# One DRAM tensor for x and context, and an early power on GpSimd

## What was changed

The arrays x (2, 128, 512) and context (4, 128, 512) of a core become one tensor of shape (128, 6, 512), so that a partition's six rows of 2 KB lie behind one another in DRAM, 12 KB in all. There are still six loads of 256 KB, in the same order on the same queue, with 128 rows of 2 KB each; rows of one load now lie 12 KB apart, where they lay back to back. GpSimd writes one more constant, 4.0, and raises it to the power -0.5 ahead of its other work; nothing reads the result. The columns of `cols` allotted after the new pair move by two places.

```diff
-def gated_cross_block(nc, x, ctx_t, gates, w_gate, w_up, w_down, hadamard, identity, out):
-    T = x.shape[0]
-    D = x.shape[2]
+def gated_cross_block(nc, inputs, gates, w_gate, w_up, w_down, hadamard, identity, out):
+    D = inputs.shape[2]
     KB = D // P
+    T = inputs.shape[1] - KB
...
-        minus_half, silu_warm = col(T), col(1)
+        minus_half, silu_warm, pow_warm = col(T), col(1), col(2)
...
             for t in range(T):
-                sp.dma_start(x_sb[:, t, :], x[t]).then_inc(x_loaded[t], 16)
+                sp.dma_start(x_sb[:, t, :], inputs[:, t, :]).then_inc(x_loaded[t], 16)
             for k in range(KB):
-                sp.dma_start(tiles(ctx_sb[:, :], KB)[:, k, :], ctx_t[k]).then_inc(ctx_loaded[k], 16)
+                sp.dma_start(tiles(ctx_sb[:, :], KB)[:, k, :], inputs[:, T + k, :]).then_inc(ctx_loaded[k], 16)
...
             pool.memset(codes[:, :, 0:1], ROUND).then_inc(code0_made, 1)
+            pool.memset(pow_warm[:, 0:1], 4.0).then_inc(powers_made, 1)
+            pool.wait_ge(powers_made, 2)
+            pool.tensor_tensor(pow_warm[:, 1:2], pow_warm[:, 0:1], minus_half[:, 0:1], ALU.pow)
...
-        own = {"x": rows.reshape(T, P, D), "ctx_t": np.asarray(ctx_2048)[b].T.reshape(D // P, P, S)}
-        maps.append({f"{k}_dram": np.ascontiguousarray(a) for k, a in {**own, **shared}.items()})
+        own = np.concatenate([rows.reshape(T, P, D), np.asarray(ctx_2048)[b].T.reshape(D // P, P, S)]).transpose(1, 0, 2)
+        maps.append({f"{k}_dram": np.ascontiguousarray(a) for k, a in {"own": own, **shared}.items()})
```

More of the change, by code:

```diff
@@ L1349 @@
         rows = np.asarray(x)[b, half * T * P:(half + 1) * T * P]
-        own = {"x": rows.reshape(T, P, D), "ctx_t": np.asarray(ctx_2048)[b].T.reshape(D // P, P, S)}
-        maps.append({f"{k}_dram": np.ascontiguousarray(a) for k, a in {**own, **shared}.items()})
+        own = np.concatenate([rows.reshape(T, P, D), np.asarray(ctx_2048)[b].T.reshape(D // P, P, S)]).transpose(1, 0, 2)
+        maps.append({f"{k}_dram": np.ascontiguousarray(a) for k, a in {"own": own, **shared}.items()})
     nc = bacc.Bacc("TRN2", target_bir_lowering=False, num_devices=CORES)
-    order = ("x", "ctx_t", "gates", "w_gate", "w_up", "w_down", "hadamard", "identity")
+    order = ("own", "gates", "w_gate", "w_up", "w_down", "hadamard", "identity")
     args = [nc.dram_tensor(f"{k}_dram", maps[0][f"{k}_dram"].shape, F32, kind="ExternalInput").ap() for k in order]
```

## The computation

```python
def xattn(x, weight):                  # weight = the context of the batch element
    xq = quant_dequant_act_1x128(x)           # e4m3 codes, one scale per row and 128 columns
    wq = quant_dequant_weight_128x128(weight) # e4m3 codes, one scale per 128x128 block
    return einsum('emk,enk->emn', xq, wq)

def h_bitlinear(x, w):                 # fwht: normalised Walsh-Hadamard transform
    xq = act_quant(fwht(x))            # 127 / absmax of the row, rounded
    wq = weight_quant(w)               # -1, 0, 1 times mean(abs(w))
    return einsum('bsh,oh->bso', xq, wq)

def ffn(x, w_gate, w_up, w_down):
    gate, up = h_bitlinear(x, w_gate), h_bitlinear(x, w_up)
    return h_bitlinear(silu(gate) * up, w_down)

x = x + tanh(g_xattn) * xattn(layernorm(x), context)
x = x + tanh(g_ffn) * ffn(layernorm(x), w_gate, w_up, w_down)
```

## Baseline

| what | value |
|---|---|
| time, median of 3 runs | 94.46 us (94.44 to 94.62) |
| span of the profiled execution, slowest core | 88.8 us (the cores: 87.4 to 88.8) |
| busy, TensorE / VectorE / ScalarE / GpSimd | 73.6 / 70.9 / 70.0 / 36.6 us |
| x loads, issue to landing, median | 3.5 us |
| context loads, issue to landing, median | 6.9 us |
| read from HBM by the core | 14.29 MB |

### Profiler output for the unedited kernel

The page is one execution under the profiler, slowest core; times in us unless marked ns, Lnnn a source line. Parts: engine busy times, 40 slices in busy tenths (PEclk is TensorE's granted clock), DMA queues, the critical chain, the costliest instruction groups (busy, mean ns, idle before and its releaser), DMA issues.

```text
span 88.8 us, 1268 instructions; the slowest of 8 cores (87.4 to 88.8 us)
## 1 busy us (share of the span) xinstructions
PE 73.6 (83%) x376; PEld 51.4 (58%) x376; DVE 70.9 (80%) x157; ACT 70.0 (79%) x116; POOL 36.6 (41%) x58
## 2 busy tenths in 40 slices
PE   4993079999996999979999999968899999726850
PEld 4993078998433568844447986424768885223310
DVE  1044898699964999899999899999999979975530
ACT  1796786867999999889999999986599998066600
POOL 1002699923800999998012000295199500000000
PEclk9999955557999999999999999999999999999999
DMA  0969999999999999999991000000000000000303
GB/s 8 306 147 303 322 329 310 306 321 340 362 343 336 310 314 366 369 303 340 351 299 74 7 0 0 0 0 0 0 0 0 0 0 0 0 4 7 114 4 118
DMA packets 3465, 14.89 MB, mean 168 GB/s; under 512 B 386, under 2 KB 1154, under 8 KB 1922
## 3 DMA queue, kind: packets, MB, share of 16 engines
q1 hardware_dynamic: 3312, 14.75, 51.0%
q10 hardware_dynamic: 146, 0.07, 0.3%
HBM read 14.29 MB, written 0.52 MB: 167 GB/s over the span
## 4 chain that ended last, share of the span: by engine, by line
PE 38%; ACT 21%; DVE 19%; issue 14%; DMA 3%; POOL 1%; DVEq 1%; POOLq 0%; ACTq 0%
ACT ternary L442 9%; PE bank L1235 8%; PE bank L1101 5%; PE bank L1137 4%; PE bank L1138 4%; PE bank L1119 4%; PE bank L1097 4%; DVE raw L860 4%; DMA x_sb<-x_dram 3%; DVE cols L957 3%; ACT stage L521 3%; ACT ternary L447 2%; PE bank L1145 2%; PE bank L1222 2%; ACT hi L528 2%
## 5 line engine op out<-in xcount | busy, mean ns | idle before, releaser
L442 ACT ACTIVATE ternary<-raw 128x2048 bf16<-128x2048 f32 (+1 forms) x12 | 18.8, 1579 | 0.0
L1097 PE MATMUL bank<-ones 128*128 128x128 f32 x74 | 14.9, 367 | 1.3 <-DVE cam L665 1.3
L1179 PE MATMUL bank<-ternary,xqT 128*128 128x512 bf16 x64 | 15.1, 380 | 0.0
L1097 PEld LDWEIGHTS bank<-ones 128*128 128x128 f32 x74 | 14.0, 278 | 1.9 <-DVE cam L665 1.3
L367 POOL TENSOR_SCALAR ternary<-raw,cols 128x2048 int16<-128x2048 f32 (+1 forms) x5 | 9.5, 1912 | 7.8 <-DVE cols L760 7.8
L447 ACT ACTIVATE ternary<-raw,cols 128x2048 int16<-128x2048 f32 (+1 forms) x8 | 12.3, 1573 | 0.3 <-DVE cols L760 0.3
L1137 PE MATMUL bank<-had_w,hi 128*128 128x256 f32 (+1 forms) x32 | 11.0, 363 | 0.0
L372 POOL TENSOR_SCALAR ternary<-ternary 128x2048 bf16<-128x2048 int16 (+1 forms) x5 | 8.9, 1787 | 4.0 <-ACT ternary L447 3.9
L1138 PE MATMUL bank<-had_w,lo 128*128 128x256 f32 (+1 forms) x32 | 10.2, 338 | 0.0
L1179 PEld LDWEIGHTS bank<-ternary,xqT 128*128 128x128 bf16 x64 | 5.8, 99 | 6.8 <-ACT stage L521 0.5
L398 POOL TENSOR_TENSOR raw<-raw 128x512 f32<-128x512 f32 x3 | 4.0, 1369 | 9.9 <-DVE raw L860 9.9
(11 more groups left out here) (122 smaller groups left out, 149.7 us busy)
## 6 DMA issues: line engine op xcount, KB each, us to landing
raw<-w_gate_dram SPq DMA_DIRECT2D x4, 1024.0 KB, 14.3
raw<-w_up_dram SPq DMA_DIRECT2D x4, 1024.0 KB, 23.9
raw<-w_down_dram SPq DMA_DIRECT2D x4, 1024.0 KB, 33.0
ctx_sb<-ctx_t_dram SPq DMA_DIRECT2D x4, 256.0 KB, 6.9
x_sb<-x_dram SPq DMA_DIRECT2D x2, 256.0 KB, 3.5
out_dram<-x_sb SPq DMA_DIRECT2D x4, 128.0 KB, 1.9
ident<-identity_dram ACTq DMA_DIRECT2D x1, 64.0 KB, 3.2
had<-hadamard_dram SPq DMA_DIRECT2D x1, 64.0 KB, 7.2
```

Source lines behind the costliest of these rows:

```text
L442: act.activation(share(ternary, m, i), share(raw, m, i), ACT.Abs, accum_out=wpart[:, SHARES * m + i:SHARES * m + i + 1]).then_inc(summed[" ...
L1097: pe.matmul(bank[7][:, 0:P], ones[:, :], ones[:, :], start=True, stop=True)
L1179: last = pe.matmul(dst[:, :], xqT[:, k, P * t:P * (t + 1)], ternary[:, m, at:at + D], start=(k == 0), stop=(k == KB - 1))
```

## On the chip

The kernel needs nearly the same time, 0.5% more.

Twenty executions of each kernel gave a median of 94.36 us before (93.92 to 95.67) and 94.82 us after (94.2 to 95.47). The ratio is 1.005, with a 95% interval of 1.0033 to 1.0067: a small loss, clear of the noise.

What follows compares the result with a forecast made beforehand. The prediction took the first 12 us to be bound by a chain from x's landing through ScalarE, GpSimd's power and VectorE's scales, with a wait for context. It summed 94.46 - 0.1 = 94.4 us, range 93.7 to 95.0 us.

Steps and rivals of the forecast that it cites:

- the likeliest case: First 12 us: load landings shift by about 0.1 to 0.2 us, the sum is near zero, 94.46 - 0.1 = 94.4 us.
- the landings hardly shift: Six loads of x and context: same number, size, order and row length, so landings likely shift only 0.1 to 0.2 us.
- The term put at -0.1 us: Net effect on the whole time of slightly shifted x and context landings: 0.1 us off 94.46 us.
- shrink by half on its way: After the x scale: of at most 1.1 us saved by earlier context, half gets through later stages, where other chains join.
- The other side: First x tile and context block land some 0.6 us later, all reaching the end: 95.0 us; slower by over 0.2%: chance 0.30.
- The early power does nothing: GpSimd's idle 6.18 us: the added pair takes nothing off the path; any saving, up to 0.5 us, ends in context's wait.
- The predicted sum: Whole kernel: 94.46 us before, less 0.1 us for shifted landings, gives 94.4 us.

## Afterwards

### Why the prediction was wrong

The prediction was 94.4 us, as good as no change, with 93.7 to 95.0 us as its range. The measured 94.82 us lies in the range; the likeliest case, a sum near zero with a small gain (94.46 - 0.1), was wrong. The kernel became slower by 0.5% (1.0033 to 1.0067).

**The cause.** The loss comes from the joined layout of the inputs, the larger part of it from the 12 KB rows, and not from the early power. With the layout changed alone, the mean span of a core at a granted clock of 0.94 rose from 88.37 to 88.78 us (0.41 us more, 0.26 to 0.58); with the power alone it was 88.30 us; with both, 88.82 us. One joined tensor that keeps each 256 KB block back to back made 88.55 us. These are later runs, mostly at a granted clock of 0.94, while the 94.82 us were measured mostly at 0.80 to 0.83.

**The failed step: the landings hardly shift.** It was said that the loads keep their number, size and order, that the landings would shift by 0.1 to 0.2 us, and that the sum would be near zero. The term put at -0.1 us measured +0.46 us in the time, and the change repeated at the 0.94 clock cost 0.44 us of the mean span. There, with 12 KB rows, the earliest context load took 6.2 to 6.3 us from issue to landing, averaged over the cores, instead of 5.6 to 5.7 us. The latest of the four shifted less, from 7.1 to 7.4 us. The one traced execution of the changed kernel from the first comparison, at the lower clock, does not show the shift: 5.45 us for the earliest and 7.2 us for the latest. The Trainium skill, in "DMA: Bandwidth & Descriptors", section "Latency and other measured facts", reports HBM copies that are slower at row pitches of large powers of two, from 512 KiB on, and advises padding the pitch or laying tiles out contiguously. At the 12 KB of this case the runs point the way of the second advice: 88.55 us for blocks back to back against 88.80 us for rows.

**How a later load reaches the end.** VectorE works in program order, and the first context maximum stands ahead of the scale of x. In the kernel before, 4 of 8 cores waited there in the traced execution; with the 12 KB rows, 6 of 8 did in each of two traced executions at the 0.94 clock, and 1 of 8 in the one at the lower clock. The scale of x started at 8.71 us (rows alone) and 8.57 us (the change) on average over the cores, against 8.18 us before and 8.35 us with the power alone. Over 56 cores of seven traced executions at the higher clock, a straight line of the span against that start has a slope of 0.79 us per us (correlation 0.60; 0.49 to 1.02 when the cores are resampled), while against the start of the first sum over x it has 0.36 (correlation 0.22). The difference of the two pairs, 8.64 - 8.27 = 0.37 us, times 0.79 is 0.29 us of the 0.43 us lost (88.80 against 88.37 us). This sum rests on a correlation, and a rival fits these cores as well: against the landing of the last weight load the slope is 0.74 (correlation 0.65). That landing does not sort the layouts, though: 48.3 us before and 48.9 us with the power alone, 49.0 and 48.9 us with 12 KB rows, 49.45 us for one tensor in blocks. When the first context maximum was moved behind both scales, so that no x scale could wait for context, 12 KB rows still cost 0.26 us (0.07 to 0.46) against the same move in the old layout. That is what the rows cost without the wait. So the wait is a likely path for a part of the loss, up to some 0.3 us by the sum above, but that share is argued and not measured; the rest has a path that was not found.

**The delay was expected to shrink by half on its way.** That estimate, made for a gain of up to 1.1 us, was not tested by itself: the slope of 0.79 over 56 cores hints at more, but its interval begins at 0.49.

**The other side was named.** The strongest way to a slower kernel was put as slower reads over a wider stretch of DRAM, with both x and context 0.6 us late and 95.0 us in the end. At the 0.94 clock the kernel went this way for context, whose earliest load was later by 0.6 us, but not clearly for x: the first sum over it started at 4.27 and 4.29 us with 12 KB rows against 4.06 and 4.17 us without, and at 3.97 us with x alone in rows.

**The early power does nothing, as forecast.** It ran at about 1 us, in GpSimd's idle time, took 0.56 us, and left the later powers at 0.55 us; the span moved by -0.07 us (-0.24 to 0.09).

**The profile before was of another clock than the time.** The predicted sum mixed a time of 94.46 us with rows of an execution of some 90.6 us. The sign was in the page: the time was 5.7 us longer than the span, where 1.8 us is what executions of these kernels show. It did not cause the miss, but it made the profiles before and after look 4.4 us apart for a loss of 0.46 us.

**What stays open.** The first comparison ran mostly at the lower clock, and the one traced execution of the changed kernel there showed a context wait on 1 core of 8 only, with the scale of x at 8.12 us against 8.18 us before. The later landing of context was traced in later runs alone, mostly at the higher clock; in one of them, with 12 KB rows and the first context maximum moved, two cores at a clock of 0.80 showed it too (6.5 and 6.3 us for the earliest), so the clock does not explain why the first comparison's execution lacks it. The size of the first loss is open too. The slowest core's time depends on how many cores are at the lower clock: in a later set of 23 executions the unchanged kernel took 94.32 us (median of 9) with two cores there, and 94.99 us (median of 5) with four or six. In the first comparison the changed kernel had six or eight cores there, and for the unchanged one the number is not on record; if it had fewer, part or all of the 0.46 us comes from that. Whether x's rows or context's cost more was not settled by time: 0.17 us (-0.05 to 0.38) and 0.34 us (0.03 to 0.67). Nor is it known why joining the tensors in blocks cost 0.17 us (0.04 to 0.30).

### What to carry to other kernels

An unchanged number, size and order of loads is no proof of an unchanged time: where the data lie in DRAM belongs to the change. Here a layout that gives a partition one long row, still read in six pieces, cost 0.41 us. Look for a wait on a load that stands, in program order, ahead of work that doesn't need it, and count on how many cores it binds; but taking it out can cost more than it saves, as the move did here (0.40 us in the old layout, and 88.97 against 88.78 us with 12 KB rows), since work that later steps needed came later. When the metric is the slowest of eight cores and the cores run at two clocks, compare cores of one clock. And before rows are added to a time, compare the span with the time: if the difference isn't the usual one, the profile shows an execution of another clock.

### What the runs showed of the hardware

The same program with the same inputs runs at two levels of mean granted clock, 0.94 and 0.80 to 0.83, and the level decides 4 us of the span: in the kernel before, 88.3 us and 92.6 us on average on one chip. The per-core view of the kernel with 12 KB rows and the moved context maximum shows both within one die (cores 0 to 3):

```profile
core 0: 88.8 us, clock 0.938
core 1: 89.0 us, clock 0.938
core 2: 92.9 us, clock 0.802
core 3: 92.9 us, clock 0.802
```

The cores fell to the lower clock in pairs: taking cores 0 and 1, 2 and 3, 4 and 5, 6 and 7 together, a clock below 0.91 was found in 150 pairs, and in 148 of them both cores had it.

On the slowest cores of the first two profiles TensorE had been busy 8.93 of 9 us at a clock of 0.50 before either outcome; between 30 and 50 us it stood at 1.00 (2.4 GHz) in one, and averaged 0.81 in the other. The Trainium skill, in "TensorE: Matmul & The Clock Gate", part 1, tells of a peak-current limiter that takes a whole die to 13/16 of the full clock when three of its cores run dense matmuls. The value of 0.81 agrees with 13/16; that two cores of a die ran low while the other two did not differs from the page, and here the measurement decides.

In the seven traced executions with all cores near 0.94, context loads that read 2 KB pieces 12 KB apart took longer than those that read them back to back: averaged over the cores the shortest of the four took 6.05 to 6.3 us against 5.5 to 5.8 us, the longest 7.4 to 7.6 us against 7.1 to 7.3 us. In the one traced execution of the first comparison's changed kernel, at 0.80 to 0.83, they did not (5.45 and 7.2 us).
